# A four-layer network on one core: tap passes as diagonal matmuls, overlapped attention blocks, a reworked end of the scan

### Which function is being tuned?

```python
def _L1_conv_ref(x, ...):
    xc, z = jnp.split(x @ W_in.T, 2, axis=-1)                 # 256 channels each
    xc = silu(conv3x3_depthwise(xc, conv_w) + conv_b)         # nine taps a channel
    xs = four orders of the image                             # rows, columns, both flipped
    dts, Bs, Cs = split(einsum('bkdl,kcd->bkcl', xs, x_proj_w))
    y = selective_scan(xs, softplus(dts ...), -exp(A_logs), Bs, Cs, Ds)   # 16 states
    y = sum of the four orders, put back
    y = layer_norm(y) * ln_w + ln_b
    return (y * silu(z)) @ W_out.T
x = x + _L0_conv_ref(_gn(x), ...)
x = x + _L1_conv_ref(_gn(x), ...)
t = t + _L2_attn_ref(_ln_t(t), ...)     # causal, one head of 128
t = t + _L2_ffn_ref(_ln_t(t), ...)      # eight experts, two chosen
t = t + _L3_attn_ref(_ln_t(t), ...)     # causal, eight heads of 16, 3136 tokens
t = t + _L3_ffn_ref(_ln_t(t), ...)      # recurrence over 3136 steps
```

### What does the change do?

Four phases are edited; the tensors that the network computes stay the same.

Scan layer, convolution: both halves get a padded image of their own; taps 7 and 8 of the first half and 6, 7 and 8 of the second are matmuls with diagonal matrices, and tap 0 is added to their sum out of PSUM in seven pieces.

```diff
-    v.memset(places["xpad"], 0.0).then_inc(xpad_zeroed.s, 1)
+    PE_TAPS = ((7, 8), (6, 7, 8))
+    for ct in range(CT):
+        ins = v.memset(places[f"xpad{ct}"], 0.0)
+    for j, (ct, tap) in enumerate(TAPS):
+        ins = v.tensor_scalar(tap_mats[:, j, :], k.ident[:], w_taps[:, ct, tap:tap + 1], None, ALU.mult)
+    # TensorE, after xc of this half
+    for i in range(CPB):
+        pe.wait_ge(xc_out.s, (b * CT + ct) * CPB + min(i + 2, CPB))
+        for tap in PE_TAPS[ct]:
+            ins = nc.tensor.matmul(ps[:, i, 0:CH], tap_mats[:, TAPS.index((ct, tap)), :], xpad[ct][...], ...)
+    # VectorE
-    for tap in range(9):
+    for i in range(CPB):
+        ins = v.scalar_tensor_tensor(image[:, i * 8:(i + 1) * 8, :], xpad[ct][:, i * 8:(i + 1) * 8, 0:HW],
+                                     w_taps[:, ct, 0:1], ps[:, i, 0:CH]..., ALU.mult, ALU.add)
+    for tap in range(1, 9):
+        if tap in PE_TAPS[ct]:
+            continue
         chain.link(v.scalar_tensor_tensor(image, src, w_taps[:, ct, tap:tap + 1], image, ALU.mult, ALU.add))
```

```diff
-    # VectorE, after scan 5
-    v.tensor_tensor(bc[64:96, p, :], projs[64:96, :], bc[64:96, p, :], ALU.subtract)
+    # GpSimd, after scan 6, then ScalarE
+    nc.gpsimd.tensor_tensor(low[:], projs[0:NB, :], bc[:, p, :], ALU.subtract).then_inc(low_ready.s, 1)
+    act.wait_ge(low_ready.s, q + 1)
+    nc.scalar.activation(bc[64:96, p, :], low[64:96, :], ACT.Copy).then_inc(split_done.s, 1)
```

```diff
-    nc.scalar.activation(std[:, i % 2, :], ps[:, 1, 0:CH], ACT.Sqrt, bias=eps[:])
-    chain.link(v.reciprocal(std[:, s, :], std[:, s, :]))
-    chain.link(v.tensor_tensor(yc[s], yc[s], over(std[:, s, :]), ALU.mult))
-    for ct in range(CT):
-        chain.link(v.tensor_scalar(yc[s][:, ct, :], yc[s][:, ct, :], ln_w..., ln_b..., ALU.mult, ALU.add))
-    v.tensor_tensor(sz[s], sz[s], yc[s], ALU.mult)
+    nc.scalar.activation(std[:, i % 2, :], ps[:, V_BANKS[i % 2], 0:CH], ACT.Ln, bias=eps[:])
+    nc.scalar.activation(std[:, i % 2, :], std[:, i % 2, :], ACT.Exp, scale=-0.5)
+    v.scalar_tensor_tensor(y[:, ct, :], y[:, ct, :], ln_w[:, ct:ct + 1], std[:, i % 2, :], ALU.mult, ALU.mult)
+    v.scalar_tensor_tensor(y[:, ct, :], y[:, ct, :], ln_b[:, ct:ct + 1], u[:, ct, cols], ALU.add, ALU.mult)
```

```diff
+    def width(I, j, c):
+        return CH if c < I else (j + 1) * TILE
```

```diff
-    def e_values(h, e, s):
-        pe.wait_ge(p_ready.s, p_ready.at(pair0(b, I, h) + e + 1))
-        for t in range(2):
-            kt = 2 * e + t
+    def quad_values(I, h, n):
+        pe.wait_ge(p_ready.s, p_ready.at(pair0(b, I, h) + 2 * n + 2))
+        for kt in range(4 * n, 4 * n + 4):
             ...
             ins = nc.tensor.matmul(ps[col:col + VC, 7, c0:CH], Vh[...], PT[...], ...)
+    TOKENS, TURNS = {0: (0, 1), 1: (2, 3)}, {4: (0, 1, 2, 3), 5: (4, 5, 6, 7)}
+    for I in range(NI):
+        for h in range(H):
+            for n in range(I + 1):
+                ...                       # scores 2n+2 and 2n+3, maxima two heads ahead, quad n
+            fold_head(I, h)
+            if I + 1 < NI and (h in TOKENS or h in TURNS):
+                for t in TOKENS.get(h, ()):
+                    tokens(I + 1, t)
+                for m in TURNS.get(h, ()):
+                    turn_heads(I + 1, m)
```

More of the change, by code:

```diff
@@ L555, in layer_norm @@
         eps = sb("eps", [C, 1])
+        out = None if keep else sb("out", [C, RING, CH])
+        stored = [sem(f"stored{s}", 16) for s in range(RING)]
         eps_set, mean_done, centred, squared, var_done, logged, inverted, done = (
@@ L570, in layer_norm, with _, step @@
         with nc.Block() as block:
+            if not keep:
+                @block.sync
+                def _(sp):
+                    for s in range(RING):
+                        sp.sem_inc(stored[s].s, stored[s].credit)
+                    def step(t, s, tail):
+                        sp.wait_ge(done.s, done.at(t + 1))
+                        sp.dma_start(k.n_rows[ds(t, 1)].rearrange("a c t -> (a c) t"), out[:, s, :]).then_inc(stored[s].s, 16)
+                    steps(sp, step)
+                    for s in range(RING):
+                        sp.wait_ge(stored[s].s, 16 * GROUPS + 16)
             @block.tensor
@@ L765, in scores, with weigh @@
                             pe.wait_ge(s_read.s, s_read.at(g + c - (1 if c else 0)))
-                            nc.tensor.matmul(ps[0:TILE, 2 * s + c % 2, 0:CH], qh[:, s, :], K[:, c * CH:(c + 1) * CH],
+                            w = width(I, j, c)
+                            nc.tensor.matmul(ps[0:TILE, 2 * s + c % 2, 0:w], qh[:, s, :], K[:, c * CH:c * CH + w],
                                              start=True, stop=True).then_inc(s_done.s, 1)
-                    def weigh(I, c, s, g):
+                    def weigh(I, j, c, s, g):
                         pe.wait_ge(pt_ready.s, pt_ready.at(g + c + 1))
-                        for t in range(TPC):
-                            first, last = c == 0 and t == 0, c == I and t == TPC - 1
+                        count = width(I, j, c) // TILE
+                        for t in range(count):
+                            first, last = c == 0 and t == 0, c == I and t == count - 1
                             ins = nc.tensor.matmul(ps[0:TILE, 6 + s, 0:C], PT[:, c % 2, t * TILE:(t + 1) * TILE],
@@ L783, in use @@
                             pe.wait_ge(pt_ready.s, pt_ready.at(g + c - (1 if c else 0)))
-                            for t in range(TPC):
+                            for t in range(width(I, j, c) // TILE):
                                 ins = nc.tensor.transpose(ps[0:TILE, 4 + c % 2, t * TILE:(t + 1) * TILE],
@@ L862, in attention_heads, with after, turn_group @@
         pair0 = lambda b, I, h: b * (H * NI * (NI + 1)) + H * I * (I + 1) + h * (2 * (I + 1))
[L864 to L877, removed]
+        quad0 = lambda b, I, h: b * (H * NI * (NI + 1) // 2) + H * I * (I + 1) // 2 + h * (I + 1)
+        head0 = lambda b, I, h: (b * NI + I) * H + h
+        def after(I, h, n):
+            if h + n < H:
+                return I, h + n
+            return (I + 1, h + n - H) if I + 1 < NI else None
+        TOKENS, TURNS = {0: (0, 1), 1: (2, 3)}, {4: (0, 1, 2, 3), 5: (4, 5, 6, 7)}
+        def turn_group(I, h):
+            return 1 if h == 0 and I > 0 else 0
         with nc.Block() as block:
@@ new lines, in _ @@
+                    for h in range(2):
+                        reduces(0, h, range(4))
+                        max_parts(0, h)
+                    for I in range(NI):
+                        for h in range(H):
+                            hn = head0(b, I, h)
+                            ahead = after(I, h, 2)
+                            if ahead is not None:
+                                units = range(4 * (ahead[0] + 1))
+                                if h == 0 and I > 0:
+                                    reduces(*ahead, units[:4])
+                                    add_to_x(I - 1)
+                                    reduces(*ahead, units[4:])
+                                else:
+                                    reduces(*ahead, units)
+                                max_parts(*ahead)
@@ new lines, in exponentials @@
+                    def exponentials(I, h, e):
+                        n = pair0(b, I, h) + e
+                        w = CH if e < 2 * I + 1 or I == 0 else CH // 2
+                        act.wait_ge(st_done.s, n + 1)
+                        act.wait_ge(quad_done.s, quad_done.at(quad0(b, I, h) + e // 2 - 1))
+                        bank = 3 + 2 * (e % 2)
+                        slot = (2 * (h % 2) * (I + 1) + e) % 4
+                        nc.scalar.activation(PT[:, slot, :, 0:w], ps[0:TILE, bank:bank + 2, 0:w], ACT.Exp,
+                                             scale=D ** -0.5).then_inc(p_ready.s, 1)
@@ new lines, in output_out @@
+                    def output_out(I):
+                        act.wait_ge(o_turned.s, b * NI + I + 1)
+                        nc.scalar.activation(oT[:], ps[:, 2, 0:CH], ACT.Copy).then_inc(ot_ready.s, 1)
+                    for t in range(TPC):
+                        tokens_out(0, t)
+                    for h in range(H):
+                        heads_turned(0, h)
+                    max_out(0, 0)
+                    exponentials(0, 0, 0)
+                    exponentials(0, 0, 1)
+                    for I in range(NI):
+                        for h in range(H):
+                            ahead, at = after(I, h, 1), turn_group(I, h)
+                            for e in range(2, 2 * (I + 1)):
+                                exponentials(I, h, e)
+                                if e == 2 and h == 0:
+                                    output_out(I - 1)
+                                if e == 2 * at + 2 and ahead is not None:
+                                    max_out(*ahead)
+                            if at == I and ahead is not None:
+                                max_out(*ahead)
```

(95 more changed lines are left out.)

682 lines of the change are left out of this document (345 added, 337 removed).

### What does the profiler show before the change?

The page is one execution under the profiler, slowest core; times in us unless marked ns, Lnnn a source line. Parts: engine busy times, 40 slices in busy tenths (PEclk is TensorE's granted clock), DMA queues, the critical chain, the costliest instruction groups (busy, mean ns, idle before and its releaser), DMA issues. The chain is left out here.

```text
span 16902.9 us, 256854 instructions
## 1 busy us (share of the span) xinstructions
PE 12347.7 (73%) x73520; PEld 6002.9 (36%) x73520; DVE 10566.6 (63%) x15591; ACT 7000.3 (41%) x14256; POOL 5494.1 (33%) x3681
## 2 busy tenths in 40 slices
PE   8957775777577757777888878978888888744444
PEld 4523332333233323334655233333333333322323
DVE  6689988998899989995544455555555555300000
ACT  5645544554355535553333133434434334422222
POOL 0058875888488848880000000000000000000000
PEclk9979887998799979998998888988888888855555
DMA  0023322333133313330000000000000000000000
GB/s 20 2 64 88 87 74 56 87 87 80 49 89 87 85 45 87 88 88 4 1 1 2 0 1 1 1 1 1 1 1 1 1 1 1 1 2 2 2 2 17
DMA packets 409133, 551.67 MB, mean 33 GB/s; under 512 B 48705, under 2 KB 407497, under 8 KB 408010
## 3 DMA queue, kind: packets, MB, share of 16 engines
q1 hardware_dynamic: 408106, 538.80, 12.3%
HBM read 525.77 MB, written 12.85 MB: 32 GB/s over the span
## 5 line engine op out<-in xcount | busy, mean ns | idle before, releaser
L1682 PE MATMUL ps<-l_hC,ident 128*128 128x392 f32 x8192 | 3505.7, 558 | 666.4 <-POOL l_hC L1941 437.3
L1941 POOL TENSOR_TENSOR l_hC<-l_G,l_Cs 128x784 f32<-128x784 f32 x2048 | 3555.1, 1752 | 556.6 <-PE ps L1682 364.2
L2047 DVE TENSOR_TENSOR_SCAN l_G<-ps,l_G 128x786 f32<-128x786 f32 x2048 | 3625.3, 1783 | 13.3 <-POOL l_G L1925 13.0
L1821 ACT ACTIVATE ps<-l_dt,l_A 128x392 f32<-128x392 f32 x4096 | 2247.6, 580 | 2521.5 <-DVE l_G L2047 2508.6
L945 DVE TENSOR_REDUCE a_maxes<-ps 112x1 f32<-112x448 f32 (+3 forms) x3584 | 1949.3, 577 | 1004.2 <-PE ps L1072 669.2
L1018 ACT ACTIVATE a_PT<-ps 112x896 f32<-112x896 f32 (+1 forms) x1792 | 1569.4, 877 | 1769.7 <-PE ps L1095 1340.8
L1682 PEld LDWEIGHTS ps<-l_hC,ident 128*128 128x128 f32 x8192 | 1591.4, 210 | 1988.3 <-POOL l_hC L1941 953.8
L1436 PE MATMUL ps<-rnn_y,rnn_v 128*32 128x4 f32 x25088 | 907.5, 205 | 1215.2 <-ACT rnn_y L1415 1150.5
L1118 PE MATMUL ps<-a_PT,a_Vh 112*32 112x448 f32 (+3 forms) x7168 | 1680.6, 541 | 1.5
L2027 DVE TENSOR_TENSOR l_G<-l_dtu,ps 128x784 f32<-128x784 f32 x1536 | 1460.6, 951 | 212.0 <-PE ps L1659 171.6
L897 POOL TENSOR_TENSOR a_junk<-a_zero 112x1 f32<-112x1 f32 x224 | 66.7, 298 | 4568.8 <-ACT a_oT L1033 3512.5
(11 more groups left out here) (313 smaller groups left out, 16389.7 us busy)
## 6 DMA issues: line engine op xcount, KB each, us to landing
l_Cs<-l_bc_rows SPq DMA_DIRECT2D x2048, 196.0 KB, 3.0
l_Bs<-l_bc_rows SPq DMA_DIRECT2D x512, 196.0 KB, 3.2
ld_xin<-in_x_dram SPq DMA_DIRECT2D x28, 224.0 KB, 2.8
l_bc_rows<-l_projs SPq DMA_DIRECT2D x128, 49.0 KB, 2.7
out_dram<-st_out SPq DMA_DIRECT2D x28, 224.0 KB, 2.5
a_bias<-in_rpb_laid_dram SPq DMA_DIRECT2D x1, 868.0 KB
a_masks<-in_causal_masks_dram SPq DMA_DIRECT2D x1, 784.0 KB
l_spread_dt<-in_spread_bc_dram SPq DMA_DIRECT2D x1, 768.0 KB
```

What stands on the lines that cost most here:

```text
L1682: nc.tensor.matmul(ps[:, Y_BANK + ct, 0:CS], k.ident[:], hC[:, n % HCS, ct, :], start=(n == 0), stop=(n == NS - 1)).then_inc(y_done.s, 1)
L1821: ins = nc.scalar.activation(cts(a_buf(n % 2))[:, ct, :], dt[:, p, ct, :], ACT.Exp, scale=A[:, kk, ct, n:n + 1])
L1941: nc.gpsimd.tensor_tensor(hC[:, n % HCS], cts(G[:, n]), Cs[:, n % CSS, :].unsqueeze(1).to_broadcast([C, CT, CS]), ALU.mult).then_inc(hc_re ...
L2047: v.tensor_tensor_scan(run(G[:, n], kk), run(a_buf(n % 2), kk), run(G[:, n], kk), 0.0, ALU.mult, ALU.add).then_inc(scan_done.s, 1)
```

### How long did it take before?

| what | before |
|---|---|
| median of 3 runs, us | 16900.88 (16899.46 to 16902.25) |
| the profiled execution's own time, us | 16904.68 |
| its span in the trace, us | 16902.9 |
| busy: TensorE / VectorE / ScalarE / GpSimd, us | 12347.7 / 10566.6 / 7000.3 / 5494.1 |
| the scan layer, from the trace | about 900 to 7,740 us |
| the first attention | about 7,740 to 9,240 us |
| the last attention | about 9,750 to 14,580 us |
| the recurrence and the store | about 14,580 us to the end |

### Did it help?

The edit saved 8.4% of the run time.

The changed kernel takes 15,484.05 us (median of 3 runs, 15,483.99 to 15,487.16) against 16,900.88 us: a ratio of 0.9162, 95% interval 0.9141 to 0.9183, or 1,417 us less. The profiled execution took 15,487.16 us, its span in the trace is 15,485.4 us.

| phase | before, us | after, us | difference |
|---|---|---|---|
| scan layer: the 128 chunks | 5936 | 5793 | -143 |
| scan layer: conv, end and set-up around them | 938 | 766 | -172 |
| first attention | 1321 | 1230 | -91 |
| last attention | 4789 | 3784 | -1005 |
| recurrence (not touched) | 2219 | 2202 | -17 |

What follows compares the result with a forecast made beforehand. It took TensorE, back to back inside heads, plus serial set-up to bound the last attention, and VectorE, then GpSimd, the scan. 16,901 - 1,150 - 300 - 260 - 90 gave about 15,100 us, range 14,750 to 15,450.

Steps and rivals of the forecast that it cites:

- Last attention: forecast 1,150 us: Last attention: hiding set-up behind heads 0 to 5 and four value matmuls in a row save 1,150 us.
- hidden set-up is the largest term: Last attention: some 1,650 us, 59 us for each of 28 blocks, are serial set-up, heads' ends and last projection.
- four value matmuls in a row take little longer than two: Last attention: column strips overlap, so a pair of key tiles falls from 1.77 to about 1.4 us.
- the sum of 3,680 us for the phase: Last attention after the change: pairs 2,500, heads' ends 430, tokens and turns 400, short blocks and image starts 350 us.
- 1.4 us a pair and 430 us for the heads' ends: Last attention: pairs at about 1.4 us take 2,500 us in all, and the heads' ends 430 us.
- 400 us for tokens and turns on TensorE and 350 for short blocks and image starts: Last attention: the rest of the phase besides pairs and heads' ends, 400 and 350 us.
- Scan chunks: forecast 300 us: Scan layer's 128 chunks: taking the low part off VectorE saves 2.4 us a chunk, 300 us, not 670.
- GpSimd's load would be the limit: Scan chunks: GpSimd, busy 41.2 us a chunk, gains 0.92 us and becomes the limit.
- its 2.4 us: Scan chunks: the saving expected per chunk, 2.4 us, giving 300 us for 128 chunks.
- Around the chunks: forecast 260 us: Between scans: conv loses 15 to 18 us, the end a reciprocal, table loads and dependency chain (about 50); 260 us in four images.
- First attention: forecast 90 us: First attention: the narrower diagonal saves 90 us.
- The case for a slower kernel: Attention stalls on exponentials and two-bank maxima; ScalarE's wait for GpSimd adds 2 us a chunk: about 17,100 us, chance slower 0.02.

### Why the prediction named the right cause and too large a gain

The main cause of the measured 1,417 us is the hidden set-up of the last attention. With each block's set-up back at its own place the kernel took 16,386.6 us, 903 more than the changed one, and that phase 4,690 instead of 3,784 us. (The set-up so put back is the changed one, 277 us longer by itself than the old, so the overlap alone would be worth less on the old set-up.) The prediction had 15,100 us with an upper bound of 15,450; the kernel takes 15,484, because three of its four terms were too large, all on the same side: 145 us in the last attention, 157 in the scan's chunks, 88 around them.

- **Last attention: forecast 1,150 us, measured 1,005.** The step that hidden set-up is the largest term held: the time between the blocks' exponentials fell from 1,317 to 168 us. So did the step that four value matmuls in a row take little longer than two: 0.96 us against 0.95 in the timelines, and with two at a time again the kernel took 352 us more.

  Of the miss, 41 us are the stretch: the prediction took 4,830 us, with edges of the layer norms in it, where the phase itself is 4,789. The rest is the sum of 3,680 us for the phase, which came to 3,784. Two of its terms were not too small: 1.4 us a pair and 430 us for the heads' ends make 1.64 us a pair, and in the last block of an image, which carries no set-up, a pair with its share of the heads' ends takes 1.51. At that rate 1,792 pairs would take 2,713 us (an estimate), not 2,930.

  The step that failed is the price of what remains, 400 us for tokens and turns on TensorE and 350 for short blocks and image starts: it came to about 1,070. The set-up behind the heads was not that cheap: the blocks take 3,549 us with it and 3,029 without it, 520 more, at nearly the same granted clock (0.91 and 0.89). The other 550 are 168 in gaps between the blocks, 66 at the phase's ends and 316 in blocks that run slower than the last one even without set-up. VectorE's maxima hold TensorE back too, though the prediction's pair price held: with maxima over half the columns the last block took 1.43 us a pair and the kernel 224 us less.
- **Scan chunks: forecast 300 us, measured 143.** The step that failed is that, once the 4.66 us subtraction left VectorE, GpSimd's load would be the limit. The subtraction took 0.56 to 7.70 us for the same work: it read two operands from SBUF, and in the timeline it ended only when GpSimd fell idle (its operands were not varied in a run). The next VectorE instruction with two SBUF operands, the rounding correction, took the wait over: 1.10 us before, 3.30 after.

  With its second operand in PSUM it took 0.95 us in 124 of 128 chunks and the chunks took 5,644 us, 293 less than before the change: near the 300 forecast, but by ending VectorE's wait and not by easing GpSimd. With GpSimd's new subtraction left out, the chunks lost only 15 us. GpSimd was busy 41.8 of 45.3 us a chunk, but the two engines stopped each other: VectorE waited through up to three GpSimd instructions, TensorE sat behind VectorE, and GpSimd then idled for TensorE.

  The moved subtraction was forecast at 0.92 us on GpSimd and took 1.36, since it waits for VectorE in its turn. The forecast also read a chunk as 47.8 us, from a stretch of 1,530 us for 32 chunks; from first to last scan they take 1,485 us, 46.4 a chunk. It does not work its 2.4 us out, so how much of the miss comes from that is not known.
- **Around the chunks: forecast 260 us, measured 172.** The reworked end came as forecast: behind the last image's chunks it takes 66.9 us instead of 119.1, about 52 an image against the 50 assumed. The convolution did not: it was to lose 15 to 18 us an image and gained 8 to 10. The step that failed counted five passes of 3.5 us as gone, put the additions of TensorE's sums at nothing and did not ask when TensorE could do its share.

  A tap pass there is 7 x 2 matmul records of 0.38 us, about 5.3 us, longer than VectorE's. Tap 0, one pass of 1.85 us before, became seven additions that wait for TensorE: 9.7 us in the first half of the first image and 14.3 in the second, where nothing hid TensorE's three passes, since ScalarE copied that half's image only after the first half's sigmoid. With those copies first the second half's additions took 4.2 us, the convolution 83.1 instead of 95.2 us and the kernel 43 us less. The first half's 9.7 us and the clearing of a second padded image (3.5 us later start) remained, so the 15 to 18 us were not reached.
- **First attention: forecast 90 us, measured 91.** The narrower diagonal is the only edit there; no run varied it by itself.
- **The case for a slower kernel** did not come: VectorE's scans waited 36.5 us in all for ScalarE's decays, so ScalarE's new wait for GpSimd cost next to nothing, and the stalls on two banks of maxima, which are real, took back a part of the gain and not all of it.

### What carries over to other kernels?

When an instruction is long because it waits for a shared resource, taking it away does not take the wait away: look for the next instruction with the same kind of operands. Work given to an idle engine is free only if its inputs are there while the engine idles, so follow the queues of the engines in between as well as the receiving one. And where a phase repeats set-up, work, set-up, work, the gaps between the work are the first thing to measure: here they fell by 1,149 us, while two values at a time instead of four cost 352. Ask too what the hidden work costs where it hides: here 520 us.

### What did the runs show of the hardware that was not expected?

- **VectorE and GpSimd on SBUF.** The correction's 3.30 us count as busy, not as a wait. The Trainium skill, "SBUF — State Buffer", section "Who interferes with whom", says that a VectorE instruction with two SBUF inputs contends with a GpSimd instruction that reads SBUF, and one with at most one SBUF input, outside the two-port modes, does not. The runs agree: 0.94 to 0.97 us in all 124 chunks with one operand in PSUM, 0.95 to 5.86 us with both in SBUF.

  GpSimd pays as well: its 96 x 392 subtraction takes 1.65 to 1.70 us where it meets the correction and 0.92 us elsewhere. The page, section "SBUF: two separate sides", also says that whichever starts first gets the shared port pair for the whole instruction. The traces show that the wait can be longer than one instruction: 5.65 us in the timeline passed over the end of one GpSimd instruction and two whole ones that followed each other without a gap. It need not last until GpSimd falls idle: in 76 of 128 chunks the correction's work ran as GpSimd came to its subtraction, with no gap before it. What lets VectorE in at one change of instruction and not at another is not shown.
- **Column strips.** Two or four 448-column float32 matmuls, each into 32 columns, take 0.95 and 0.96 us if nothing else is between them. With a full-width product between two and two, each half took 0.94 to 0.95 us of its own, and 332 us of the phase came back. The Trainium skill, "TensorEngine Tiling (Array Packing)", section "Key Properties", says that tiles operate independently; the 0.96 us for four agree. It also says that a change of the tiling mode drains the engine; no run here shows a drain by itself.
- **The recurrence**, which the change does not touch, takes 2,219 us before and 2,201 to 2,203 us in all seven traces with the change. That was not explained.
